# A macaron block on one core: the first pair's high part in products of 256 columns, the second flag read ahead of unit 6, queues reordered

## The chip, the core and the metric

The kernel runs on one core of a Trainium2 chip. Metric is the device time in microseconds (us) of one execution; the median of a few runs is given. The core has a matrix engine (TensorE, PE in the profile; its weight loads are PEld), VectorE (DVE), ScalarE (ACT), GpSimd (POOL) and SyncE (SP), which here issues every DMA. Each engine works through its own list of instructions in the order in which they are written, and waits at semaphores for the others.

## The reference

Four sequences of 256 tokens, 256 wide, in fp32. Cut to what is computed:

```python
def _L0_ffn_ref(x, wq_gate, s_gate, wq_up, s_up, wq_down, s_down):   # 256 -> 704 -> 256
    gate = silu(x @ ((wq_gate - 128) * s_gate[:, None]).T)
    up = x @ ((wq_up - 128) * s_up[:, None]).T
    return (gate * up) @ ((wq_down - 128) * s_down[:, None]).T

def _hgrn_forward(x, Wi, Wf, Wg, g_norm_weight, Wo):
    gate = sigmoid(x @ Wf.T)
    i_in = silu(x @ Wi.T) * (1 - gate)
    o = scan(o[t] = gate[t] * o[t-1] + i_in[t])                      # along the sequence
    g = x @ Wg.T
    out = g * rsqrt(mean(g * g) + 1e-5) * g_norm_weight * silu(o)
    return out @ Wo.T

x = x + 0.5 * ffn(layernorm(x))
x = x + hgrn(layernorm(x))
x = x + 0.5 * ffn(layernorm(x))
```

The weights of the ffn are integers, held as int32.

## The kernel before

**Precision.** TensorE multiplies in fp32r, which keeps fewer bits than fp32. So each activation is split in two: a high part, the value rounded to fp32r (`xt_hi`, `hp` first half), and a low part, the rest (`xt_lo`, `hp` second half). ScalarE casts the high part out of PSUM or SBUF, and VectorE or GpSimd subtracts it from the value to get the low one. A product is a high product and a low product, summed in PSUM. Integer weights minus 128 are exact in fp32r here. That this holds is found at run time: ScalarE sums the squares of each piece of the weights (`check_squares`), GpSimd takes the maximum (`check`, line 342), and TensorE's sequencer loads it as a number (`load_flag`, line 1250). Three flags are read so: 0 for the first pieces, 1 for the gate and up weights, 2 for the down weights. Behind each a branch (`pe.If`) leaves out the products for the weights' low part.

**Tiles.** 1024 tokens are eight tiles of 128, four pairs of 256 (a pair is a sequence), two groups of 512. `xn` is the normalised x, TensorE transposes it (`transposes`, line 1040) into `xt_ps`, and the high and low parts are taken from there. One gate or up product of 128 outputs by 512 tokens is a unit; eleven units make one group of one ffn, numbered 0 to 10, gate and up in turn. `ring` (four PSUM banks) and `pair_ps` (two) take them. ScalarE applies silu to the gate (line 491), VectorE multiplies with up into `h32` (line 743), then come `h_high` and `h_lo`, and `down` (line 1166) makes a pair of output tiles, evacuated and scaled into `delta` (line 802) and added to x (`add_ffn`, lines 809 and 367).

**The first units.** Units 0 to 5 of the first group are the early ones: their products start with pair 0 alone, while the weights and pair 1 are still coming. `early_high(p, m)` is the high product of pair p for unit m, 256 columns (line 1068); `early_high_tile(t, m)` is the same for one tile of pair 0, 128 columns (line 1094). `early_low(p, m)` gives the low product, of pair 1 only one half; after flag 0, `early_end(m)` gives the other half and says that unit m is done:

```python
def early_low(p, m):
    if m == 0:
        if p == 0:
            pe.wait_ge(first_lo, 1)
        pe.wait_ge(xt_lo_ready, p + 1)
```

From unit 6 on, `gate_up_high` (line 1125) and `gate_up_low` (line 1131) take 512 columns, with the branch on flag 1 ahead of the low product.

**Order.** There is no scheduler: each engine's list is written out by hand, step by step, and tables say which engine takes a step that two can do (`ADD_BY_DVE`, `H_LO_BY_DVE` by number of the h chunk, `AT_LO_BY_DVE`), and in which order the attention units come (`ATTN_ORDER`). SyncE issues all loads at the start, in one order that both kernels share: the two tiles of pair 0, weights and x in turn, then w_down and the attention weights.

**Around the start.** VectorE takes the statistics of a pair of x (`layer_stats`, line 689), which waits for the load of that pair, aggregates them (`layer_variance`, lines 694 and 696), GpSimd raises them to the power -0.5 (`layer_rstd`, line 354), and VectorE or ScalarE normalises. `layer_shift` (line 723) prepares ScalarE's normalising (line 468). `xt_low(s, p)` (line 730) is the low part of pair p of stage s, `low(i)` (line 763) the low part of piece i of the weights, which only the branches use. `cast_down` and `low_down` are the same for w_down.

**Attention.** Three units for each pair of tokens: forget gate, input, g. VectorE scans; `sum_of_squares`, `mean_square` and `out_rms` make the rms of g; `gated_high`, `gated_lo` split the gated output; `out_pair` (line 1062) multiplies with Wo.

Of the kernel before, what the change touches and what calls it, by code (L numbers as in the profile page):

```python
# [50 lines left out]
PIECES = (2, 2, 2, 3, 2)  # L51
# [3 lines left out]
GATES = 3  # L55
# [12 lines left out]
ATTN_ORDER = ((0, 0), (0, 1), (0, 2), (1, 0), (1, 1), (1, 2), (2, 0), (2, 1), (2, 2), (3, 0), (3, 1), (3, 2))  # L68
# [5 lines left out]
def macaron_kernel(nc, x_in, w_gu_in, w_down_in, scales_in, s_down_in, w_attn_in, out):  # L74
    with ExitStack() as ctx:
# [218 lines left out]
        def _(pool):  # L294
# [96 lines left out]
            layer_rstd(0, 2)  # L391
            cast(4)
            check(1)
# [15 lines left out]
            add_ffn(0, 2)  # L409
            sum_of_squares(0)  # L410
            layer_rstd(1, 2)
            gated_lo(0)
            out_rms(0)
            layer_rstd(1, 3)
            gated_lo(1)
            out_rms(1)
            layer_rstd(2, 0)
# [3 lines left out]
            out_rms(2)  # L421
            gated_lo(3)
            out_rms(3)
            layer_rstd(2, 2)
# [3 lines left out]
            h_lo(1, 1, 2)  # L428
            add_ffn(1, 0)
            h_lo(1, 1, 3)  # L430
            add_ffn(1, 2)

        @block.scalar
        def _(act):
# [142 lines left out]
            h_high(0, 0, 0)  # L577
            normalise(0, 3)
            silu_gate(0, 0, 3)
# [4 lines left out]
            h_high(0, 0, 2)  # L584
            silu_gate(0, 0, 5)
            h_high(0, 0, 3)
            silu_gate(0, 1, 0)
            h_high(0, 0, 4)
            check_squares(len(PIECES))
# [11 lines left out]
            attn_weights_high(GATES)  # L601
            normalise(1, 0)
            xt_high(1, 0)
            h_high(0, 1, 2)
            silu_gate(0, 1, 4)
            h_high(0, 1, 3)
            silu_gate(0, 1, 5)
            h_high(0, 1, 4)
            h_high(0, 1, 5)
            tail_copy(0, 1)  # L610
            tanh_of_f(0)
            forget_gate(0)
            silu_of_i(0)
            normalise(1, 1)
            square_of_g(0)
            silu_of_o(0)
            xt_high(1, 1)
            normalise(1, 2)
            tanh_of_f(1)
            gated_high(0)  # L620
            forget_gate(1)
            xt_high(1, 2)
# [17 lines left out]
            square_of_g(3)  # L640
            xt_high(2, 0)
            xt_high(2, 1)
            silu_of_o(3)
            gated_high(3)
            silu_gate(1, 0, 0)
            silu_gate(1, 0, 1)
            normalise(2, 2)
            h_high(1, 0, 0)
            h_high(1, 0, 1)
            silu_gate(1, 0, 2)  # L650
            xt_high(2, 2)
            normalise(2, 3)
            silu_gate(1, 0, 3)
            h_high(1, 0, 2)
            xt_high(2, 3)
            silu_gate(1, 0, 4)
            silu_gate(1, 0, 5)
            h_high(1, 0, 3)
            silu_gate(1, 1, 0)
            h_high(1, 0, 4)  # L660
            silu_gate(1, 1, 1)
            silu_gate(1, 1, 2)
            h_high(1, 0, 5)
            tail_copy(1, 0)
            silu_gate(1, 1, 3)
            h_high(1, 1, 0)
            h_high(1, 1, 1)
            h_high(1, 1, 2)
            h_high(1, 1, 3)
            silu_gate(1, 1, 4)  # L670
# [6 lines left out]
        def _(dve):  # L677
# [225 lines left out]
            h_product(0, 0, 2)  # L903
            xt_low(0, 2)
# [111 lines left out]
        def _(pe):  # L1016
# [275 lines left out]
            gu_bits = load_flag(1)  # L1292
# [139 lines left out]
```

## Time and profile before

| | |
|---|---|
| median of 3 runs | 105.59 us (105.57 to 105.93) |
| the profiled execution | 105.35 us, span 103.3 us |
| TensorE busy | 98.9 us, 96% of the span |
| weight loads | 90.3 us, 87% |
| VectorE | 82.5 us, 80% |
| ScalarE | 72.6 us, 70% |
| GpSimd | 45.6 us, 44% |
| granted clock of TensorE | 1.00, that is 2.4 GHz |

The span runs from the first to the last instruction. The table of busy times says which engine is full. The waits say what each engine stood still for. The timeline has single instructions: start, duration, engine, line, what is written from what, and in brackets the idle time before it. TensorE's own busy time is the end of a model, since products overlap; the starts of products and weight loads are read instead. Waits of TensorE's sequencer appear as "issue".

### The profile page before, as it was taken

What the parts mean: (1) busy time and instruction counts of PE and PEld (TensorE: products, weight loads), DVE (VectorE), ACT (ScalarE), POOL (GpSimd) and SP (SyncE); (2) the same over time, 40 slices, a digit from 0 to 9 for tenths busy, and PEclk for the clock granted to TensorE, in tenths of its full rate; (3) what the DMA queues carried; (4) which work ended last, traced back from release to release, by engine and by line L of the source; (5) the groups of instructions that cost most, each with busy time, mean ns of one, the idle gap of its engine ahead of it and who ended that gap; (6) DMA issues with size and microseconds to landing.
All of it is one profiled execution on the core that took longest, in us unless ns stands there. A gap on an engine that the chain in (4) does not pass through costs nothing.

```text
span 103.3 us, 2004 instructions
## 1 busy us (share of the span) xinstructions
PE 98.9 (96%) x660; PEld 90.3 (87%) x660; DVE 82.5 (80%) x191; ACT 72.6 (70%) x132; POOL 45.6 (44%) x55
## 2 busy tenths in 40 slices
PE   5999999999999999999999999999999999999980
PEld 5989968787889899999999999889877888989970
DVE  0498999988996987999599997994957965879761
ACT  5298999999894797747779398746877856757000
POOL 3223959752659464540904825254650000455040
PEclk9999999999999999999999999999999999999999
DMA  2999970000000000000000000000000000003025
GB/s 80 290 357 374 319 303 13 0 0 3 6 3 0 6 0 0 0 6 0 0 0 0 6 0 0 0 0 6 3 0 0 0 6 0 0 6 102 24 84 196
DMA packets 3515, 5.67 MB, mean 55 GB/s; under 512 B 432, under 2 KB 2608, under 8 KB 3376
## 3 DMA queue, kind: packets, MB, share of 16 engines
q1 hardware_dynamic: 3504, 5.51, 15.6%
q8 instruction: 8, 0.13, 0.5%
q14 instruction: 3, 0.02, 0.1%
HBM read 4.46 MB, written 1.05 MB: 53 GB/s over the span
## 4 chain that ended last, share of the span: by engine, by line
PE 96%; DVE 1%; issue 0%
PE pair_ps L1166 20%; PE ring L1131 17%; PE ring L1062 17%; PE ring L1125 17%; PE pair_ps L1062 7%; PE xt_ps L1040 5%; PE pair_ps L1020 5%; PE ring L1068 3%; PE pair_ps L1068 2%; PE xt_ps L1166 1%; PE ring L1094 1%; PE xt_ps L1030 1%; DVE delta L869 0%; DVE x L876 0%; DVE zeros L879 0%
## 5 line engine op out<-in xcount | busy, mean ns | idle before, releaser
L1131 PE MATMUL ring<-xt_lo,w_gu 128*128 128x512 f32 x76 | 24.2, 399 | 0.3 <-issue 0.3
L1125 PE MATMUL ring<-xt_hi,w_gu 128*128 128x512 f32 x76 | 23.7, 393 | 0.0
L361 POOL TENSOR_TENSOR hp<-h,hp 128x512 fp32r<-128x512 f32 x11 | 15.4, 1413 | 18.8 <-ACT hp L500 18.8
L1166 PEld LDWEIGHTS pair_ps<-w_dn,hp 128*128 128x128 f32 x165 | 21.0, 191 | 1.1 <-issue 0.4
L1166 PE MATMUL pair_ps<-w_dn,hp 128*128 128x256 f32 x165 | 21.9, 285 | 0.0
L743 DVE SCALAR_TENSOR_TENSOR h<-ring,scales,silu_g 128x512 f32<-128x512 f32 (+1 forms) x23 | 17.2, 747 | 3.4 <-ACT silu_g L491 2.8
L491 ACT ACTIVATE silu_g<-ring,scales 128x512 f32<-128x512 f32 (+1 forms) x23 | 15.6, 685 | 5.1 <-PE ring L1131 5.1
L1125 PEld LDWEIGHTS ring<-xt_hi,w_gu 128*128 128x128 f32 x76 | 14.0, 188 | 3.0
L1131 PEld LDWEIGHTS ring<-xt_lo,w_gu 128*128 128x128 f32 x76 | 13.3, 189 | 3.1 <-issue 1.1
L468 ACT ACTIVATE xn<-x,shift,rstd 128x256 f32<-128x256 f32 x20 | 10.9, 595 | 4.8 <-DVE shift L723 4.8
L1062 PE MATMUL ring<-xt_hi,w_at_hi 128*128 128x256 f32 x48 | 14.0, 291 | 0.0
L1062 PE MATMUL ring<-xt_hi,w_at_lo 128*128 128x256 f32 x48 | 13.6, 283 | 0.0
L1062 PE MATMUL ring<-xt_lo,w_at_hi 128*128 128x256 f32 x48 | 13.6, 282 | 0.0
L354 POOL TENSOR_TENSOR rstd<-var_eps,neg_half 128x2 f32<-128x2 f32 x12 | 9.1, 758 | 9.8 <-DVE var_eps L696 9.6
L500 ACT CAST hp<-h 128x512 fp32r<-128x512 f32 x20 | 12.2, 618 | 1.2 <-DVE h L743 1.1
L689 DVE BATCH_NORM_STATS2 stats<-x 128x6 f32<-128x256 f32 x24 | 9.1, 418 | 2.3 <-DMA x<-x_in 2.0
L373 POOL TENSOR_TENSOR hp<-state,hp 128x512 fp32r<-128x512 f32 x4 | 5.2, 1289 | 11.6 <-ACT hp L559 11.6
L730 DVE TENSOR_TENSOR xt_lo<-xt_ps,xt_hi 128x512 fp32r<-128x512 f32 x11 | 7.5, 688 | 2.5 <-ACT xt_hi L475 2.2
L1062 PEld LDWEIGHTS ring<-xt_hi,w_at_hi 128*128 128x128 f32 x48 | 9.2, 191 | 0.2 <-issue 0.2
L1062 PEld LDWEIGHTS ring<-xt_lo,w_at_hi 128*128 128x128 f32 x48 | 9.2, 191 | 0.0
L1062 PEld LDWEIGHTS ring<-xt_hi,w_at_lo 128*128 128x128 f32 x48 | 9.2, 191 | 0.0
L753 DVE TENSOR_TENSOR hp<-h,hp 128x512 fp32r<-128x512 f32 x9 | 7.6, 841 | 1.3 <-ACT hp L500 1.2
(86 smaller groups left out, 168.5 us busy)
## 6 DMA issues: line engine op xcount, KB each, us to landing
w_gu_raw<-w_gu_in SPq DMA_DIRECT2D x4, 256.0 KB, 3.7
w_at_raw<-w_attn_in SPq DMA_DIRECT2D x1, 1024.0 KB, 10.3
x<-x_in SPq DMA_DIRECT2D x3, 256.0 KB, 3.8
w_dn_raw<-w_down_in SPq DMA_DIRECT2D x1, 768.0 KB, 7.0
out<-x SPq DMA_DIRECT2D x3, 256.0 KB, 2.2
w_gu_raw<-w_gu_in SPq DMA_DIRECT2D x1, 384.0 KB, 5.4
x<-x_in SPq DMA_DIRECT2D x2, 128.0 KB, 2.1
out<-x SPq DMA_DIRECT2D x2, 128.0 KB, 1.9
```

The lines of the kernel that those rows point to most:

```text
L354: pool.tensor_tensor(rstd[:, pair_tiles(p)], var_eps[:, pair_tiles(p)], neg_half[:, :], ALU.pow).then_inc(rstd_ready, 1)
L361: pool.tensor_tensor(hp[:, FULL + c, cols], h32[:, n % SLOTS, :], hp[:, c, cols].bitcast(F32), ALU.subtract).then_inc(h_lo_by_pool, 1)
L468: last = act.activation(xn[:, t, :], x[:, t, :], ACT.Identity, bias=shift[:, t:t + 1], scale=rstd[:, t:t + 1])
L491: act.activation(silu_g[rows(c), n % SLOTS, :], row(bank(u))[src, :], ACT.Silu, scale=scales[src, c:c + 1]).then_inc(silu_ready, 1)
L500: act.copy(hp[:, c, cols], h32[:, n % SLOTS, :]).then_inc(h_hi_ready, 1)
L689: dve.bn_stats(stats[:, t, :], x[:, t, :]).then_inc(stats_done, 1)
L743: dve.scalar_tensor_tensor(out=h32[r, n % SLOTS, :], in0=row(bank(u))[r, :], scalar=scales[r, HC + c:HC + c + 1], in1=silu_g[r, n % SLOTS, :],
L753: dve.tensor_tensor(lo, h32[r, n % SLOTS, :], hi.bitcast(F32), ALU.subtract).then_inc(h_lo_by_dve, 1)
L1062: last = pe.matmul(ps, w, v, start=(j == 0), stop=(j == len(parts) - 1))
L1125: pe.matmul(row(bank((f, g, m))), w_gu[:, m, k, :], xt_hi[:, k, cols], start=(k == 0), stop=False)
L1131: last = pe.matmul(row(bank((f, g, m))), w_gu[:, m, k, :], xt_lo[:, k, cols], start=False, stop=(k == KD - 1))
L1166: last = pe.matmul(ps, hp[:, part, cols], w_dn[:, c, :], start=(part == 0), stop=(part == HPARTS - 1))
```

## The change

The change has three parts in words: units 0 and 1 take the high part of pair 0 in products of 256 columns instead of two of 128; the second flag is read before the high product of unit 6 instead of behind it; and steps on all four computing engines stand in another order or go to another engine. The work is the same otherwise.

The tables and the start of each list:

```diff
-ADD_BY_DVE = ((0, 0), (0, 1), (0, 3), (1, 1))
-H_LO_BY_DVE = (2, 4, 5, 10, 11, 14, 15, 16, 17, 18, 19, 22, 23)
+ADD_BY_DVE = ((0, 0), (0, 2), (0, 3), (1, 1), (1, 2))
+H_LO_BY_DVE = (3, 4, 5, 7, 8, 10, 11, 17, 18, 20, 21, 22, 23)
-AT_LO_BY_DVE = (0, 3)
+AT_LO_BY_DVE = ()
-ATTN_ORDER = ((0, 0), (0, 1), (0, 2), (1, 0), (1, 1), ...
+ATTN_ORDER = ((0, 0), (0, 1), (0, 2), (1, 1), (1, 0), ...
...
@@ GpSimd
+            check(1)
             cast(4)
-            check(1)
             layer_rstd(0, 3)
             cast_down(1)
             h_lo(0, 0, 0)
             h_lo(0, 0, 1)
-            cast_down(0)
-            h_lo(0, 0, 3)
+            h_lo(0, 0, 2)
             check(2)
+            attn_weights_low(0)
             attn_weights_low(1)
-            attn_weights_low(2)
             layer_rstd(1, 0)
             h_lo(0, 1, 0)
-            h_lo(0, 1, 1)
-            h_lo(0, 1, 2)
+            attn_weights_low(2)
+            add_ffn(0, 1)
             h_lo(0, 1, 3)
...
@@ ScalarE
             tail_copy(0, 0)
+            silu_gate(0, 1, 1)
             attn_weights_high(0)
-            attn_weights_high(1)
-            silu_gate(0, 1, 1)
+            silu_gate(0, 1, 2)
             h_high(0, 1, 0)
             h_high(0, 1, 1)
+            attn_weights_high(1)
             attn_weights_high(2)
-            silu_gate(0, 1, 2)
...
@@ VectorE
             layer_variance(0, 2)
+            layer_stats(0, 3)
             xt_low(0, 1)
-            layer_stats(0, 3)
             layer_shift(0, 2)
+            low(2)
             layer_variance(0, 3)
-            low(2)
             low(0)
             h_product(0, 0, 0)
+            h_product(0, 0, 1)
             layer_shift(0, 3)
-            h_product(0, 0, 1)
             low(3)
+            h_product(0, 0, 2)
+            h_product(0, 0, 3)
             low(4)
-            h_product(0, 0, 2)
             xt_low(0, 2)
-            h_product(0, 0, 3)
             xt_low(0, 3)
+            cast_down(0)
             h_product(0, 0, 4)
...
@@ TensorE
-            early_high_tile(0, 0)
-            early_high_tile(1, 0)
-            early_high_tile(0, 1)
-            early_high_tile(1, 1)
+            early_high(0, 0)
+            early_high(0, 1)
...
             early_high(1, 3)
+            early_high(1, 4)
+            early_high(1, 5)
             early_low(1, 0)
             early_low(1, 1)
             early_low(1, 2)
-            early_high(1, 4)
             early_low(1, 3)
-            early_high(1, 5)
             early_low(1, 4)
             early_low(1, 5)
             head_bits = load_flag(0)
...
             early_end(4)
+            early_end(5)
             transposes(0, 2)
-            early_end(5)
+            gu_bits = load_flag(1)
             gate_up_high(0, 0, 6)
-            gu_bits = load_flag(1)
             gate_up_low(0, 0, 6, gu_bits)
...
-            down(0, 2, dn_bits)
+            down_begin(0, 2)
             attn_unit(0, 2)
+            down_end(0, 2, dn_bits)
...
+            attn_unit(1, 1)
             attn_unit(1, 0)
-            attn_unit(1, 1)
...
-            gate_up_high(1, 0, 3)
+            gate_up_low(1, 0, 2, gu_bits)
+            gate_up(1, 0, 3, gu_bits)
+            gate_up_high(1, 0, 4)
             out_pair(3)
```

Later in the lists steps change places in the same way (the second ffn's h products and low parts, the sums of squares go to GpSimd, two more low parts of the first ffn to VectorE).

In the instructions the change looks as follows at three places. The lines of the new kernel are up to two higher on VectorE.

VectorE's list at the low part of pair 1 (`xt_lo` out of `xt_ps`), in the kernel before:

```order
L694 BN_AGGR mean_var<-stats 128x2 x2
L696 TENSOR_SCALAR var_eps<-mean_var 128x2
L730 TENSOR_TENSOR xt_lo<-xt_ps,xt_hi 128x2x256
L689 BN_STATS stats<-x 128x6 x2
L723 TENSOR_SCALAR shift<-mean_var,rstd 128x1 x2
```

and now:

```order
L696 BN_AGGR mean_var<-stats 128x2 x2
L698 TENSOR_SCALAR var_eps<-mean_var 128x2
L691 BN_STATS stats<-x 128x6 x2
L732 TENSOR_TENSOR xt_lo<-xt_ps,xt_hi 128x2x256
L725 TENSOR_SCALAR shift<-mean_var,rstd 128x1 x2
```

The two statistics of x, those of pair 3, have moved ahead of the subtraction.

TensorE's list from the high products of pair 1 to the first flag (`max_sq` is what the flags are read from), in the kernel before:

```order
L1068 MATMUL ring<-xt_hi,w_gu 128x256 x8
L1068 MATMUL ring<-xt_lo,w_gu 128x256 x3
L1068 MATMUL pair_ps<-xt_hi,w_gu 128x256 x2
L1068 MATMUL ring<-xt_lo,w_gu 128x256
L1068 MATMUL pair_ps<-xt_hi,w_gu 128x256 x2
L1068 MATMUL pair_ps<-xt_lo,w_gu 128x256 x2
L1250 TENSOR_LOAD max_sq
```

and now:

```order
L1068 MATMUL ring<-xt_hi,w_gu 128x256 x8
L1068 MATMUL pair_ps<-xt_hi,w_gu 128x256 x4
L1068 MATMUL ring<-xt_lo,w_gu 128x256 x4
L1068 MATMUL pair_ps<-xt_lo,w_gu 128x256 x2
L1250 TENSOR_LOAD max_sq
```

All twelve high products of pair 1 stand ahead of the low ones now; six low products are left between the first of them and the flag, where ten products were.

TensorE's list behind the first flag, from the products that close units 0 to 5 to the branch of unit 6, in the kernel before:

```order
L1068 MATMUL ring<-xt_lo,w_gu 128x256 x4
L1068 MATMUL pair_ps<-xt_lo,w_gu 128x256
L1040 MATMUL xt_ps<-ident,xn 128x128 x4
L1068 MATMUL pair_ps<-xt_lo,w_gu 128x256
L1125 MATMUL ring<-xt_hi,w_gu 128x512 x2
L1250 TENSOR_LOAD max_sq
L1250 ISA x2
L1147 COMPARE_AND_BRANCH
```

and now:

```order
L1068 MATMUL ring<-xt_lo,w_gu 128x256 x4
L1068 MATMUL pair_ps<-xt_lo,w_gu 128x256 x2
L1040 MATMUL xt_ps<-ident,xn 128x128 x4
L1250 TENSOR_LOAD max_sq
L1250 ISA x2
L1125 MATMUL ring<-xt_hi,w_gu 128x512 x2
L1147 COMPARE_AND_BRANCH
```

The load of the second flag stands between the transposes and the high product of unit 6; only the branch is left between that unit's high and low products.

## Rows read from the trace of the kernel before

**Rows 1.** The page's busy table: engine, busy us (share of the span), instructions

```profile
PE 98.9 (96%) x660; PEld 90.3 (87%) x660; DVE 82.5 (80%) x191; ACT 72.6 (70%) x132; POOL 45.6 (44%) x55
```

**Rows 2.** The waits, weight loads (PEld): who waited for whom, us, times, longest

```profile
PEld ring L1131 <- issue: 1.1, 3, 0.7
PEld pair_ps L1166 <- issue: 0.4, 1, 0.4
```

**Rows 3.** Timeline, TensorE, 6 to 13 us: start, us, engine, line, out<-in, count

```profile
6.56 1.21 PE L1094 MATMUL ring<-xt_hi,w_gu 128*128 128x128 f32 x8
...
7.61 0.68 PE L1068 MATMUL ring<-xt_hi,w_gu 128*128 128x256 f32 x4
...
9.09 0.60 PE L1040 MATMUL xt_ps<-ident,xn 128*128 128x128 f32 x4
...
12.63 0.64 PE L1068 MATMUL ring<-xt_lo,w_gu 128*128 128x256 f32 x4
```

**Rows 4.** Timeline, TensorE at unit 6, and the weight loads at 19.9

```profile
13.85 0.70 PE L1125 MATMUL ring<-xt_hi,w_gu 128*128 128x512 f32 x2
14.80 0.73 PE L1131 MATMUL ring<-xt_lo,w_gu 128*128 128x512 f32 x2 [0.25 <-issue]
15.37 0.62 PE L1125 MATMUL ring<-xt_hi,w_gu 128*128 128x512 f32 x2
...
19.90 0.30 PEld L1131 LDWEIGHTS ring<-xt_lo,w_gu 128*128 128x128 f32 x2 [0.23 <-issue]
```

**Rows 5.** TensorE's sequencer by line: the value load, and the branch behind flag 0

```profile
L1250 PEldq TENSOR_LOAD <-max_sq x3: 302/311/492, 11.1 to 24.9; - x3
...
L1113 PEldq COMPARE_BRANCH  x1: 366/366/366, 12.0 to 12.0; - x1
```

**Rows 6.** Timeline, VectorE, 10 to 20 us

```profile
10.34 0.69 DVE L730 TENSOR_TENSOR xt_lo<-xt_ps,xt_hi 128x512 fp32r<-128x512 f32 x1 [0.23 <-ACT xt_hi L475]
10.95 0.74 DVE L689 BATCH_NORM_STATS2 stats<-x 128x6 f32<-128x256 f32 x2
...
13.73 0.75 DVE L743 SCALAR_TENSOR_TENSOR h<-ring,scales,silu_g 128x512 f32<-128x512 f32 x1 [0.24 <-ACT silu_g L491]
...
18.91 0.69 DVE L730 TENSOR_TENSOR xt_lo<-xt_ps,xt_hi 128x512 fp32r<-128x512 f32 x1
```

**Rows 7.** The load of x for pair 3: its issue; its size and us to landing

```profile
5.03 0.43 SPq L265 DMA_DIRECT2D x<-x_in  x1
...
x<-x_in SPq DMA_DIRECT2D x1, 256.0 KB, 5.5
```

**Rows 8.** Timeline, ScalarE: the first casts of xt_hi, the first silu

```profile
6.14 0.69 ACT L480 CAST xt_hi<-xt_ps 128x256 fp32r<-128x256 f32 x2 [0.20 <-PE xt_ps L1030]
...
13.01 1.27 ACT L491 ACTIVATE silu_g<-ring,scales 128x512 f32<-128x512 f32 x2
```

**Rows 9.** Timeline, GpSimd and VectorE at 89 us: two subtractions that overlap

```profile
89.22 1.30 POOL L361 TENSOR_TENSOR hp<-h,hp 128x512 fp32r<-128x512 f32 x1 [12.83 <-ACT hp L500]
...
89.40 1.67 DVE L753 TENSOR_TENSOR hp<-h,hp 128x512 fp32r<-128x512 f32 x1
```

**Rows 10.** Timeline, 26 to 34 us: GpSimd, VectorE's add, ScalarE's normalising, the transposes

```profile
26.81 1.58 POOL L349 TENSOR_TENSOR w_at_lo<-w_at_raw,w_at_hi 128x512 fp32r<-128x512 f32 x1 [1.93 <-ACT w_at_hi L521]
...
28.73 0.69 DVE L809 TENSOR_TENSOR x<-x,delta 128x512 f32<-128x512 f32 x1
...
31.88 1.09 ACT L468 ACTIVATE xn<-x,shift,rstd 128x256 f32<-128x256 f32 x2 [0.93 <-DVE shift L723]
...
33.52 0.60 PE L1040 MATMUL xt_ps<-ident,xn 128*128 128x128 f32 x4
```

**Rows 11.** Timeline, VectorE: a step over half of w_down

```profile
23.74 0.95 DVE L776 SCALAR_TENSOR_TENSOR w_dn_lo<-w_dn_raw,w_dn 128x768 fp32r<-128x768 int32 x1
```

**Rows 12.** Timeline at 75 us: ScalarE's normalising of pair 3, TensorE's transposes of it

```profile
75.59 1.09 ACT L468 ACTIVATE xn<-x,shift,rstd 128x256 f32<-128x256 f32 x2 [0.59 <-DVE shift L723]
...
77.48 0.60 PE L1040 MATMUL xt_ps<-ident,xn 128*128 128x128 f32 x4
```

More of the change, by code:

```diff
@@ L421, in _ @@
             out_rms(2)
+            sum_of_squares(3)
             gated_lo(3)
+            layer_rstd(2, 2)
             out_rms(3)
[L424 removed]
             h_lo(1, 0, 0)
@@ L427, in _ @@
             h_lo(1, 0, 1)
-            h_lo(1, 1, 2)
+            h_lo(1, 0, 2)
+            h_lo(1, 0, 3)
+            h_lo(1, 0, 4)
+            h_lo(1, 1, 1)
             add_ffn(1, 0)
-            h_lo(1, 1, 3)
-            add_ffn(1, 2)
         @block.scalar
@@ L614, in _ @@
             normalise(1, 1)
+            silu_of_o(0)
             square_of_g(0)
-            silu_of_o(0)
             xt_high(1, 1)
+            attn_weights_high(GATES)
+            gated_high(0)
             normalise(1, 2)
             tanh_of_f(1)
-            gated_high(0)
+            xt_high(1, 2)
             forget_gate(1)
-            xt_high(1, 2)
             silu_of_i(1)
@@ L925, in _ @@
             ffn_evac(0, 1)
-            add_ffn(0, 1)
+            h_lo(0, 1, 1)
             xt_low(1, 0)
+            h_product(0, 1, 4)
+            h_lo(0, 1, 2)
             layer_stats(1, 1)
-            h_product(0, 1, 4)
             h_product(0, 1, 5)
+            layer_variance(1, 1)
             h_lo(0, 1, 4)
+            scale_w_o()
             h_lo(0, 1, 5)
-            layer_variance(1, 1)
-            attn_weights_low(GATES)
             gate_input(0)
             layer_shift(1, 1)
+            scan(0)
             ffn_evac(0, 2)
-            scan(0)
+            add_ffn(0, 2)
             layer_stats(1, 2)
+            xt_low(1, 1)
             layer_variance(1, 2)
-            xt_low(1, 1)
+            gated_output(0)
             layer_shift(1, 2)
             ffn_evac(0, 3)
-            gated_output(0)
             add_ffn(0, 3)
+            read_mean_square(0)
             layer_stats(1, 3)
-            read_mean_square(0)
             layer_variance(1, 3)
             xt_low(1, 2)
+            layer_shift(1, 3)
             gate_input(1)
-            layer_shift(1, 3)
             scan(1)
             attn_evac(0)
-            sum_of_squares(1)
             gated_output(1)
+            read_mean_square(1)
             layer_stats(2, 0)
             xt_low(1, 3)
-            read_mean_square(1)
             layer_variance(2, 0)
@@ L975, in _ @@
             attn_evac(2)
-            read_mean_square(3)
             layer_stats(2, 2)
             h_product(1, 0, 0)
+            read_mean_square(3)
             layer_variance(2, 2)
+            h_product(1, 0, 1)
             layer_shift(2, 2)
             attn_evac(3)
-            h_product(1, 0, 1)
             layer_stats(2, 3)
             layer_variance(2, 3)
+            layer_shift(2, 3)
             h_product(1, 0, 2)
-            layer_shift(2, 3)
+            h_product(1, 0, 3)
             xt_low(2, 2)
-            h_product(1, 0, 3)
             xt_low(2, 3)
             h_product(1, 0, 4)
-            h_lo(1, 0, 2)
             h_product(1, 0, 5)
-            h_lo(1, 0, 3)
             h_product(1, 1, 0)
+            h_lo(1, 0, 5)
             h_product(1, 1, 1)
-            h_lo(1, 0, 4)
-            h_lo(1, 0, 5)
+            h_lo(1, 1, 0)
             h_product(1, 1, 2)
-            h_lo(1, 1, 0)
             h_product(1, 1, 3)
-            h_lo(1, 1, 1)
+            h_product(1, 1, 4)
+            h_lo(1, 1, 2)
+            h_lo(1, 1, 3)
             ffn_evac(1, 0)
-            h_product(1, 1, 4)
             h_product(1, 1, 5)
@@ L1371, in _ @@
             gate_up(1, 1, 5, gu_bits)
-            gate_up_high(1, 1, 6)
+            gate_up(1, 1, 6, gu_bits)
+            gate_up(1, 1, 7, gu_bits)
+            gate_up(1, 1, 8, gu_bits)
+            gate_up_high(1, 1, 9)
             down_begin(1, 0)
-            gate_up_low(1, 1, 6, gu_bits)
-            gate_up(1, 1, 7, gu_bits)
-            gate_up_high(1, 1, 8)
+            gate_up_low(1, 1, 9, gu_bits)
+            gate_up_high(1, 1, 10)
             down_end(1, 0, dn_bits)
-            gate_up_low(1, 1, 8, gu_bits)
-            gate_up(1, 1, 9, gu_bits)
-            gate_up(1, 1, 10, gu_bits)
+            gate_up_low(1, 1, 10, gu_bits)
             down(1, 1, dn_bits)
```

70 lines of the change are left out of this document (33 added, 37 removed).

## The prediction

> **What bounds the kernel now.** I read the busy table first: TensorE is busy for 98.9 of 103.3 us [rows 1]. So every microsecond in which a product starts late is a microsecond of time, and an edit on VectorE, ScalarE or GpSimd counts only through a product that waits for it. Busy time hides short waits, because the ends of products are modelled; so I went on to the waits of the weight loads. Before low products of 512 columns they have three gaps without a releaser, 1.1 us in all, and one of 0.4 before a down product [rows 2]. Nothing else in that view is over 0.2, but for the start. The steady rhythm shows what is normal: four products of 256 columns take 0.52 us (7.61 to 8.13, where the low products start), about 0.12 each [rows 3]; two of 512 take 0.46.
>
> The gap of 0.7 is at the second flag, one of 0.23 at the first low product of the second group of tokens (19.90) [rows 4], that of 0.4 at the first down product. The flag is the large one: the high product of unit 6 starts at 13.85 and its low product at 14.80, where 0.46 to 0.54 would do, and the next 0.57 (to 15.37) is 0.11 over the rhythm [rows 4]. That is the reading of a value by TensorE's sequencer: a load of 302 to 492 ns, register work of about 150, a check, then a branch [rows 5]. In the same first 20 us VectorE has hardly a hole: from the product at 13.73 to the end of the xt_lo subtraction at 19.60 it idles 0.13 us (one subtraction starts at 18.91, after 18.78) [rows 6]. So here two engines are full, and a gain on TensorE can be lost to VectorE.
>
> **The 256-column products.** Eight products of 128 columns take 1.05 us (6.56 to 7.61) [rows 3]; four of 256 take 0.48 to 0.52. But they must now wait for both halves of xt_hi, whose second cast ends at 6.14+0.69 = 6.83 [rows 8], and start at about 6.98, against 6.56. So the products after them start at 6.98+0.50 = 7.48 instead of 7.61. The gain is 0.13 to 0.16, and the transposes of pair 1 move from 9.09 to 8.94 [rows 3].
>
> **What VectorE does with it.** Here the reorder costs. Statistics of pair 3 now stand ahead of the xt_lo subtraction of pair 1. The load of x for pair 3 is issued at 5.03 and takes 5.5 us: it lands at 10.5 [rows 7]. In the kernel before, VectorE started that subtraction at 10.34 and took up the statistics at 10.95, when the data had landed [rows 6]. Now it stands idle until 10.54, spends 0.66 (10.95 to 11.61, where the next starts, at 0.74 with its tail) on the statistics, and subtracts from 11.20 to 11.89, against 11.03: 0.86 late.
>
> Who waits: the low products of pair 1, and behind them, on TensorE's sequencer, the first flag. Two pairs of high products are pulled ahead of the low ones and cover part: from 10.47-0.16 twelve products fill to 11.75, so the stall of the products themselves is about 0.25. The flag chain is worse. In the kernel before, it ran from the end of the subtraction (11.03) to the end of the branch at 12.04+0.37 = 12.40 [rows 5, 6], 1.37 us, and the products behind it, due at 12.63 anyway [rows 3], did not feel it. Now it starts at 11.89 and ends at 13.26, or at 13.07 if its load takes the 0.30 of the other two instead of 0.49. The products that close units 0 to 5 then start at 13.13 to 13.33 instead of 12.63: 0.50 to 0.70 late.
>
> ScalarE's first silu follows unit 0 by 0.38 (12.63 to 13.01) [rows 3, 8]: 13.48 to 13.68. (The normalising ahead of it, whose shift follows the subtraction, ends near 13.3.) VectorE's first h product came 0.72 after that silu started (13.73) [rows 6]: now 14.20 to 14.40. From there to the last xt_lo of the group VectorE has the same nine steps in another order, 5.87 us less the idle 0.13 and the overlap at that hole, 5.66: 19.86 to 20.06, against 19.60, **0.26 to 0.46 late**.
>
> **What TensorE does with it.** The second flag is now read before the high product of unit 6; its chain lies beside six closing products and four transposes, and the low product needs only the branch, which the high product covers. Price of the old place: 0.95-0.54 = 0.41 plus 0.11 after it, **0.52 gone** [rows 4]. The late close of 0.50 to 0.70 eats this: unit 7 starts at 15.3 to 15.5, against 15.37. Then the low product of unit 0 of the second group waits for that last xt_lo. Its weights were loaded at 19.90, 0.30 after 19.60 [rows 4]; now 20.16 to 20.36. So TensorE is 0.26 to 0.46 late there, and both gains are spent before it.
>
> At the first down product 0.06 to 0.08 comes back: its wait at 25.7 for VectorE is met in time, and the third flag's chain holds it by nearly as much. The cast of half of w_down goes from GpSimd to VectorE, where a step of as many elements takes 0.95 [rows 11]; it stands before the fifth h product, which unit 2 of the second group needs: 20.0+0.9+0.74 = 21.6, due at about 21.7. I take 0 of 0 to 0.15. With the two I get 0.18 to 0.38 late plus that, 0.3 in the middle.
>
> **The rest of the reorder** I cost at nothing. The down product of pair 2 is split round an attention unit, units (1,0) and (1,1) change places, the last output pair moves behind two more half units. The nearest edge is that last one: the output is 0.63 us later, and the normalising of pair 3 ended at 75.59+1.09 = 76.68 for transposes at 77.48 [rows 12], 0.80 ahead; the stage's own work on VectorE, moved ahead of other products, gives some of it back, and 0.2 to 0.5 is left. In other places I find 0.3 to 0.9. If such a cover is gone, the price is what is missing, a few tenths each. Below nothing there is little: the gaps of rows 2 are all that could go, and the large ones are dealt with above.
>
> **A rule against the change.** When VectorE's subtraction h_lo met one on GpSimd, which had started 0.18 earlier (89.22 for 1.30), it took 1.67, until 0.55 after GpSimd's end; alone such a step of 128x512 takes 0.69 [rows 9, 10]. The Trainium skill (SBUF — State Buffer, section "Who interferes with whom") says why: a VectorE instruction with two SBUF inputs and a GpSimd instruction that reads SBUF share a port pair under an exclusive lock, and the second to issue blocks until the first is done. The trace agrees, with that 1.67. Without the rule the sum is the 0.3 above; with it the next case comes in.
>
> **Rivals.**
> 1. *The port collides at x + delta of pair 0* (slower). VectorE adds at 28.73; GpSimd's subtraction for the attention weights ran at 26.81 [rows 10]. The change gives GpSimd one such subtraction more ahead of it and puts ScalarE's casts, which it needs, behind two silus. I work out GpSimd's second subtraction at about 28.8 and VectorE's add at 28.75 to 28.95: a tie. If GpSimd is first, the add ends at about 30.3 instead of 29.5, the normalising (31.88+1.09 = 32.97 before) [rows 10] ends at about 33.9, and the transposes at 33.52 [rows 10], by then due at 33.8, start at about 34.1. It decides from 0.1 us of order: 0.3 more, 106.2, and up to 0.4 above if h_lo collides again at 34 to 37. For: the tie. Against: in the kernel before this place has no wait.
> 2. *Both gains land* (faster): 0.13 to 0.16 and 0.52 in full, 104.9. For: TensorE is busy 96%. Against: VectorE's dense stretch ends in a wait of TensorE. It would need an xt_lo that is 0.5 earlier than 19.60, or a landing before 10.0.
> 3. *The statistics find their data*: if the landing came early or the wait were hidden, the close comes at about 12.5 and xt_lo at 19.4, a gain of about 0.2: 105.4.
> 4. *The terms cancel*: the 0.52 and the 0.13 pay for the late xt_lo exactly, or the order binds nowhere: 105.6.
>
> **How the numbers follow.** The profiled execution took 105.35 around its span of 103.3; the sum is made against it and gives 105.65. The median of the runs is 105.59, 0.24 above, so the forecast is 105.59+0.3 = 105.9. Chances: forecast 0.45 (own range 105.7 to 106.1), rival 1 0.27, rival 2 0.08, rival 3 0.13, rival 4 0.07. The bound of what a measurement can tell is 0.5%, 0.53 us: 105.06 and 106.12. Faster: rival 2 and a little, 0.10. Slower: two thirds of rival 1 and a tail of the forecast (the cast, pair 3), 0.27. Same: 0.63. The range 105.1 to 106.5 leaves out rival 2 and the worst of rival 1.
>
> **What would show it.** Right: an idle of about 0.4 on VectorE before the statistics of pair 3, ended by a DMA; the xt_lo subtraction of pair 1 ending near 11.9; the closing products near 13.2; no gap between the high and low product of unit 6; the weight load near 20.2 after a gap. Wrong: closing products before 12.7 (then rivals 2 or 3), or a gap of weight loads near 34 (rival 1). A wait anywhere after 40 us would be a cover that I took to hold.

## The result

The changed kernel is slower: 106.35 us in the median of 14 executions (105.90 to 108.08) against 105.81 for the kernel before in the same runs. The ratio is 1.0055, with an interval of 1.0032 to 1.0079; that is 0.58 us, 0.34 to 0.84. The forecast was 105.9 against 105.59, a loss of 0.3.

Its executions lie further apart than those of the kernel before. Measured once more at the end (run after_again), twelve of them went from 105.39 to 107.27, with a median of 106.65, and 17 of the kernel before from 105.36 to 106.51, with 105.90. The ratio given there is 1.0011 (0.9971 to 1.0050), no loss that can be told from nothing, but the comparison leaves out whatever is over 1.5% above a kernel's fastest execution, here four of the twelve. Over all executions of that run the medians lie 0.75 us apart. The experiments connect a part of this spread with the loss.

### The profile page after: what moved, and what is told of

It reads as the page before. It is cut to its first block, busy times and chain, and to the rows that moved or that the text cites. A ratio compares the mean times of both kernels' runs of the same rounds, so it can differ in the third digit from the quotient of the medians.

```text
span 103.9 us, 1981 instructions
## 1 busy us (share of the span) xinstructions
PE 99.2 (95%) x656; PEld 90.5 (87%) x656; DVE 83.2 (80%) x189; ACT 71.9 (69%) x132; POOL 48.2 (46%) x57
## 4 chain that ended last, share of the span: by engine, by line
PE 90%; DVE 5%; ACT 1%; issue 1%; POOL 1%; DVEq 0%
PE pair_ps L1166 17%; PE ring L1062 17%; PE ring L1125 16%; PE ring L1131 15%; PE pair_ps L1062 7%; PE pair_ps L1020 5%; PE xt_ps L1040 5%; PE ring L1068 4%; PE pair_ps L1068 2%; DVE x L811 2%; PE xt_ps L1166 1%; ACT xn L470 1%; PE xt_ps L1030 1%; DVE stats L691 1%; POOL rstd L354 1%
## 5 line engine op out<-in xcount | busy, mean ns | idle before, releaser
L477 ACT CAST xt_hi<-xt_ps 128x512 fp32r<-128x512 f32 x11 | 6.4, 586 | 2.4 <-PE xt_ps L1040 2.4
```

## The profile after

The profiled execution took 106.18 us, its span is 103.9. The busy table, and of the waits of the weight loads those that answer to [rows 2] with one that is new:

```profile
PE 99.2 (95%) x656; PEld 90.5 (87%) x656; DVE 83.2 (80%) x189; ACT 71.9 (69%) x132; POOL 48.2 (46%) x57
```

```profile
PEld ring L1131 <- issue: 0.9, 3, 0.5
PEld xt_ps L1040 <- ACT xn L470: 0.7, 1, 0.7
PEld pair_ps L1166 <- issue: 0.6, 2, 0.4
```

The longest gap ahead of a low product is now 0.5 instead of 0.7, and it stands elsewhere. A wait of 0.7 for ScalarE's normalising is new. To place the loss, I take the start of the same products in both profiles (before, after, difference):

| product | before | after | later |
|---|---|---|---|
| first high product of pair 1 | 10.47 | 10.93 | 0.46 |
| unit 7, group 1 | 15.37 | 15.30 | -0.07 |
| unit 1, group 2 | 20.48 | 20.70 | 0.22 |
| low product of unit 5, group 2 | 27.67 | 28.05 | 0.38 |
| transposes of the second stage | 33.52 | 34.35 | 0.83 |
| output of pair 2 | 64.95 | 65.62 | 0.67 |
| first product of the last down pair | 97.48 | 98.08 | 0.60 |

**The first 0.46 is not the change.** TensorE's first products, on zeros, are the same 22 in both kernels and start at the same 1.04. Timeline of TensorE, first of the kernel before, then of the changed one (start, us, instructions):

```profile
3.76 1.90 PE L1020 MATMUL pair_ps<-zeros 128*128 128x128 f32 x10
5.69 0.73 PE L1030 MATMUL xt_ps<-ident,xn 128*128 128x128 f32 x4
```

```profile
3.77 2.34 PE L1020 MATMUL pair_ps<-zeros 128*128 128x128 f32 x10
5.90 1.06 PE L1030 MATMUL xt_ps<-ident,xn 128*128 128x128 f32 x4
```

Ten products took 1.90 in the one and 2.34 in the other. From start to start they are 0.213 us apart at first and 0.112 later, about half, as between the two levels of 1.2 and 2.4 GHz. The step came at 5.04 before and at 6.75 here, while the granted clock reads 1.00 in both; so it isn't shown that the clock is what changes. The late start goes with this step and not with the change: three runs below that keep the shorter products of 128 columns (only_stats, three, hybrid), and in which the step came at about 7.0, start pair 1 at 11.02 to 11.08.

**Then the places of the forecast.** VectorE, TensorE and the weight load at the second group, to be read against [rows 3, 4, 6]:

```profile
9.93 0.18 DVE L698 TENSOR_SCALAR var_eps<-mean_var 128x2 f32<-128x2 f32 x1
10.12 0.75 DVE L691 BATCH_NORM_STATS2 stats<-x 128x6 f32<-128x256 f32 x2
10.79 0.69 DVE L732 TENSOR_TENSOR xt_lo<-xt_ps,xt_hi 128x512 fp32r<-128x512 f32 x1
...
12.37 0.64 PE L1068 MATMUL ring<-xt_lo,w_gu 128*128 128x256 f32 x4
...
13.09 0.64 PE L1068 MATMUL ring<-xt_lo,w_gu 128*128 128x256 f32 x4
...
14.30 0.70 PE L1125 MATMUL ring<-xt_hi,w_gu 128*128 128x512 f32 x2
14.84 0.63 PE L1131 MATMUL ring<-xt_lo,w_gu 128*128 128x512 f32 x2
15.30 0.62 PE L1125 MATMUL ring<-xt_hi,w_gu 128*128 128x512 f32 x2
...
20.13 0.30 PEld L1131 LDWEIGHTS ring<-xt_lo,w_gu 128*128 128x128 f32 x2 [0.52 <-issue]
```

The statistics found their data: there is no wait in front of them. The subtraction started 0.03 after xt_hi (10.76), and the closing products (13.09) follow the low ones in rhythm, six of them in 0.72. The stall of unit 6 is gone (0.54 from high to low product). The low product of unit 0 in the second group waits for its xt_lo until 20.13. Counted from the first high product of pair 1, unit 1 of the second group comes 0.24 earlier than before (9.77 us behind it instead of 10.01). So up to here this execution is the prediction's third rival, statistics that find their data, which was priced at a gain of about 0.2.

**And a collision at 29 us**, the first rival ([rows 10] before):

```profile
28.98 1.29 POOL L349 TENSOR_TENSOR w_at_lo<-w_at_raw,w_at_hi 128x512 fp32r<-128x512 f32 x1 [0.83 <-ACT w_at_hi L523]
...
29.05 1.76 DVE L811 TENSOR_TENSOR x<-x,delta 128x512 f32<-128x512 f32 x1
...
33.21 1.09 ACT L470 ACTIVATE xn<-x,shift,rstd 128x256 f32<-128x256 f32 x2 [2.89 <-DVE shift L725]
...
34.35 0.66 PE L1040 MATMUL xt_ps<-ident,xn 128*128 128x128 f32 x4 [0.29 <-ACT xn L470]
```

GpSimd was 0.07 earlier; the add took 1.76 instead of 0.69, and the transposes stood at 34.35, 0.92 behind the low product at 33.43, where 0.46 is the rhythm.

So this execution shows a late start that is no part of the change, a small gain behind it, and a collision. None of them is the step on which the forecast rested. Whether this is the usual execution is what the runs had to tell.

## The experiments

Ratios are to the kernel before, measured on the same chip between the runs of each kernel.

**First four: each part by itself.**

*stats_back*, the reorder on VectorE undone:

```diff
-            layer_stats(0, 3)
             xt_low(0, 1)
+            layer_stats(0, 3)
```

> The changed kernel with VectorE's statistics of pair 3 back behind the xt_lo subtraction of pair 1. Theory A (as forecast, VectorE waits for the landing of pair 3 in most executions, though not in the one profiled): xt_lo of pair 1 follows its xt_hi at once, the closing products come up to 0.5 earlier, and 0.2 to 0.3 us come back, to 0.2 to 0.4 above the kernel before. Theory B (the data is there by the time xt_hi is, and what was late in the profiled execution was TensorE's own start): within 0.1 of the changed kernel, 0.5 to 0.6 above the kernel before. In the profile: theory A a start of that subtraction within 0.3 of the end of the cast, theory B the same start as in the changed kernel to 0.1.

Measured: 0.9977 (0.9950 to 1.0004), 105.64 us. By the two ratios that is 0.8 us less than the changed kernel, more than either theory had. Theory A has the place right, with some three times its price; B falls. The profile of this run does not show where the gain comes from: its closing products start 2.15 behind pair 1, as in that of the changed kernel (2.16). And at 29 us VectorE was first in it, so a part of the 0.8 may be the collision that did not happen. What the step costs by itself is left to only_stats below.

*port_free*:

```diff
             attn_weights_low(0)
-            attn_weights_low(1)
             layer_rstd(1, 0)
+            attn_weights_low(1)
             h_lo(0, 1, 0)
```

> The changed kernel with one edit: GpSimd takes the second attention weight's low part behind layer_rstd(1, 0) instead of ahead of it, so that nothing on GpSimd overlaps VectorE's x + delta of pair 0. Theory A (the two meet at a lock): the add takes 0.69 us instead of 1.76, the normalising of (1, 0) ends about 1 us earlier, the transposes at 34 lose their wait of 0.46, and the time falls by 0.4 to 0.5 against the changed kernel, to 0.0 to 0.2 above the kernel before. Theory B (the loss lies in the first 20 us, and the wait at 34 only stands where slack would be found later): less than 0.15 comes back, 0.4 or more above the kernel before.

Measured: 1.0161 (1.0123 to 1.0199), slower still. The add took 0.69, from 29.61, and the transposes lost their wait, as theory A says; but GpSimd's work had been put off to where it is waited for. Its subtractions then stood back to back, and VectorE's own subtractions met them. At the first attention unit TensorE waited for VectorE's xt_lo, which ended at 37.21 behind an h_lo that had taken 1.80 beside GpSimd's step; the last attention weight's low part was done at 36.06. A second wait, of 0.79 at 43.40, was for an h_lo:

```profile
34.76 1.30 POOL L349 TENSOR_TENSOR w_at_lo<-w_at_raw,w_at_hi 128x512 fp32r<-128x512 f32 x1
...
34.80 1.80 DVE L755 TENSOR_TENSOR hp<-h,hp 128x512 fp32r<-128x512 f32 x1
36.53 0.68 DVE L732 TENSOR_TENSOR xt_lo<-xt_ps,xt_hi 128x512 fp32r<-128x512 f32 x1
...
37.27 0.19 PEld L1062 LDWEIGHTS ring<-xt_hi,w_at_hi 128*128 128x128 f32 x1 [0.81 <-issue]
```

So the edit tells nothing of the time that the collision costs. Its profile tells something else, since its first 25 us are those of the changed kernel:

```profile
8.78 0.75 DVE L691 BATCH_NORM_STATS2 stats<-x 128x6 f32<-128x256 f32 x2 [0.39 <-DMA x<-x_in]
...
10.29 0.82 POOL L309 TENSOR_SCALAR w_gu<-w_gu_raw 128x768 fp32r<-128x768 int32 x1
...
10.32 0.83 DVE L698 TENSOR_SCALAR var_eps<-mean_var 128x2 f32<-128x2 f32 x1
11.05 0.74 DVE L691 BATCH_NORM_STATS2 stats<-x 128x6 f32<-128x256 f32 x2
11.71 0.67 DVE L732 TENSOR_TENSOR xt_lo<-xt_ps,xt_hi 128x512 fp32r<-128x512 f32 x1
...
13.01 0.40 PE L1068 MATMUL pair_ps<-xt_lo,w_gu 128*128 128x256 f32 x2
13.73 0.74 PE L1068 MATMUL ring<-xt_lo,w_gu 128*128 128x256 f32 x4 [0.32 <-issue]
```

Here is the stall of the forecast, with another cause. VectorE's var_eps, two numbers a partition and 0.18 us in the changed kernel's profile, took 0.83, until GpSimd's cast of weight piece 3 was over. GpSimd had started 0.03 earlier; in the profiles of the two kernels VectorE was first. Behind it came the statistics (0.66) and then the subtraction, which ended at 12.38 instead of 11.48, and 1.35 later the closing products, 0.72 behind the start of two products that need 0.24. The Trainium skill (SBUF — State Buffer, section "Who interferes with whom") has the rule: a VectorE tensor_scalar can enter a mode that takes both ports, and then it and a GpSimd instruction exclude each other, whichever comes second. These two rows agree. Which of the two is second can't be read from the starts alone: in stats_back the same step started 0.12 ahead of the cast, and was held all the same.

```profile
9.91 0.97 DVE L698 TENSOR_SCALAR var_eps<-mean_var 128x2 f32<-128x2 f32 x1
...
10.02 0.83 POOL L309 TENSOR_SCALAR w_gu<-w_gu_raw 128x768 fp32r<-128x768 int32 x1
```

The first of port_free's rows says why var_eps came to stand beside the cast. The statistics of pair 2, which var_eps needs, had waited 0.39 for their load; in the profiles of the two kernels they had no such wait, and var_eps started at 9.93 and 9.94.

*only_flag* and *only_256*, both on the kernel before:

```diff
+            gu_bits = load_flag(1)
             gate_up_high(0, 0, 6)
-            gu_bits = load_flag(1)
```

```diff
-            early_high_tile(0, 0)
-            early_high_tile(1, 0)
-            early_high_tile(0, 1)
-            early_high_tile(1, 1)
+            early_high(0, 0)
+            early_high(0, 1)
```

> The kernel before with one edit on TensorE: the value of the second flag is loaded ahead of the high product of unit 6. Theory A (VectorE's dense stretch binds: the forecast): the 0.4 to 0.5 at unit 6 go, but the first low product of the second group still waits for the xt_lo subtraction that ends at 19.48 to 19.60; 0.05 to 0.15 us faster than the kernel before. Theory B (the low part moves up with TensorE): 0.4 to 0.5 faster. In the profile unit 7 should start near 14.9 instead of 15.37 by either, and the weight load of the first low product near 19.8 (A) or near 19.45 (B).

> The kernel before with one edit: units 0 and 1 take the first pair's high part in four products of 256 columns instead of eight of 128. By the forecast the products behind them come 0.13 to 0.16 earlier, and at most as much is won; since ScalarE's first silu stands behind its own normalising and VectorE's stretch is full, 0 to 0.1 us is left at the end. The rival, that the wait for the second half of xt_hi costs more than the shorter products give, would make it 0.1 to 0.3 slower. The pace of TensorE's first products (0.213 apart at first, 0.112 later) changes at 5.0 us in one execution and at 6.8 in another; if that is chance, the profile here shows it at any place in between, whatever the edit.

Measured: only_flag 0.9954 (0.9930 to 0.9977), only_256 0.9992 (0.9971 to 1.0014). The 256-column products are worth nothing that can be measured. The second flag is worth 0.5 us, theory B's gain. Yet its profile shows theory A's mark:

```profile
15.36 0.62 PE L1125 MATMUL ring<-xt_hi,w_gu 128*128 128x512 f32 x2
...
20.09 0.30 PEld L1131 LDWEIGHTS ring<-xt_lo,w_gu 128*128 128x128 f32 x2 [0.41 <-issue]
```

Unit 7 came no earlier than before, the first products of pair 1 having started 0.18 later, and the weight load waited for VectorE. Counted from those products to the first of the last down pair, only_flag took 86.90 us, the kernel before 87.01 and only_256 87.26. So 0.1 to 0.4 of the gain is in the profiles, and the rest isn't settled. Part of the answer is that the profile of the kernel before, 105.35, is better than its usual execution: var_eps was not held there, and was in only_flag (0.83) and only_256.

**Second four: the links of the chain.** If the loss is var_eps behind the cast, then the statistics, then the first flag, to take out any one should win it back, and the one moved step should bring it about in the kernel before.

*after_flag0*, on the changed kernel:

```diff
+            head_bits = load_flag(0)
             early_low(1, 0)
...
-            head_bits = load_flag(0)
             rest_of_early(head_bits)
```

> The changed kernel with one edit on TensorE: the value of the first flag is loaded ahead of the low products of pair 1 instead of behind them. Theory A (the xt_lo subtraction of pair 1 is late, and the chain of the first flag, some 1.2 to 1.4 us of load, register work and branch, starts only behind it): with the load done beforehand only the branch is left; the closing products start within 0.9 of the end of that subtraction or at once behind the low products, and 0.4 to 0.6 us come back, to 0.0 to 0.2 above the kernel before. Theory B (the closing products wait for something else, or the loss lies elsewhere): within 0.15 of the changed kernel, 0.4 to 0.7 above the kernel before.

Measured: 0.9976 (0.9961 to 0.9992), 0.8 us less than the changed kernel. In its profile var_eps was held (0.53) and the subtraction later still, and yet:

```profile
11.91 0.67 DVE L732 TENSOR_TENSOR xt_lo<-xt_ps,xt_hi 128x512 fp32r<-128x512 f32 x1
...
12.63 0.74 PE L1068 MATMUL ring<-xt_lo,w_gu 128*128 128x256 f32 x4 [0.22 <-DVE xt_lo L732]
...
13.45 0.64 PE L1068 MATMUL ring<-xt_lo,w_gu 128*128 128x256 f32 x4
```

The low products waited 0.22 for it, and the closing ones followed 0.87 behind its end (12.58), where port_free needed 1.35. At 29 us VectorE was first here too, so not all of the 0.8 need be the flag's.

*after_rstd*, on the changed kernel:

```diff
             check(0)
-            cast(3)
             layer_rstd(0, 2)
+            cast(3)
```

> The changed kernel with one edit on GpSimd: layer_rstd(0, 2) stands ahead of the cast of weight piece 3 instead of behind it, so that the cast can't start until VectorE's var_eps of pair 2 is done. Theory A (in most executions that cast starts first, and var_eps, 0.17 us alone, is held until it ends, 0.6 to 0.8 late, and the statistics and the xt_lo subtraction behind it): var_eps takes 0.17 to 0.2 in every profile, the subtraction ends 0.5 to 0.7 after the cast of xt_hi, and 0.3 to 0.6 us come back against the changed kernel. Theory B (the subtraction waits for the landing of pair 3): no change against the changed kernel, 0.4 to 0.7 above the kernel before, and an idle of VectorE ahead of the statistics that a DMA ends.

Measured: 1.0001 (0.9978 to 1.0025), 0.57 us less than the changed kernel. Its profile:

```profile
10.09 0.17 DVE L698 TENSOR_SCALAR var_eps<-mean_var 128x2 f32<-128x2 f32 x1
...
10.86 0.67 DVE L732 TENSOR_TENSOR xt_lo<-xt_ps,xt_hi 128x512 fp32r<-128x512 f32 x1
...
28.91 1.29 POOL L349 TENSOR_TENSOR w_at_lo<-w_at_raw,w_at_hi 128x512 fp32r<-128x512 f32 x1 [0.83 <-ACT w_at_hi L523]
...
28.97 1.77 DVE L811 TENSOR_TENSOR x<-x,delta 128x512 f32<-128x512 f32 x1
```

The lock at 10 us is gone, the one at 29 is there. Its twelve times fall in two groups of six, 105.31 to 105.61 and 106.08 to 106.48, with nothing between; the profiled execution, 106.10, is of the upper one. That fits the collision, which cost 0.46 at 34 us, but only one of the twelve was seen, so it isn't shown.

*only_stats*, the kernel before with VectorE's step alone:

```diff
+            layer_stats(0, 3)
             xt_low(0, 1)
-            layer_stats(0, 3)
```

> The kernel before with one edit on VectorE: the statistics of pair 3 stand ahead of the xt_lo subtraction of pair 1. Theory A (this step alone makes most of the loss, through the first flag's chain): 0.4 to 0.9 us slower than the kernel before, the closing products up to 0.7 later behind a gap that stands between the low products of pair 1 and them; least where var_eps is not held by GpSimd's cast. Theory B (the step costs only together with the early high products or with the rest of the reorder): within 0.2 of the kernel before.

Measured: 1.0058 (1.0038 to 1.0077). The one step makes a loss of 0.6. Its profile is of its fastest execution (105.94) and shows the forecast's own cause, small:

```profile
10.38 0.75 DVE L689 BATCH_NORM_STATS2 stats<-x 128x6 f32<-128x256 f32 x2 [0.27 <-DMA x<-x_in]
...
13.17 0.68 PE L1068 MATMUL ring<-xt_lo,w_gu 128*128 128x256 f32 x4
```

VectorE waited 0.27 for the landing. The closing products at 13.17 follow the low ones (12.93) in rhythm, so here it cost nothing.

*three*, on the kernel before: the edits of only_flag, after_flag0 and after_rstd together.

> The kernel before with three edits: the second flag's value is loaded ahead of the high product of unit 6 (alone 0.4 faster in the first runs), the first flag's ahead of the low products of pair 1, and layer_rstd(0, 2) stands ahead of GpSimd's cast of weight piece 3. Theory A (the lock of var_eps and the first flag's chain cost something in the kernel before too): 0.6 to 0.9 faster than the kernel before. Theory B (the kernel before has the slack to hide both, since its low products cover them): 0.3 to 0.5 faster, as with the second flag alone.

Measured: 0.9938 (0.9915 to 0.9961); a second time, as three_again, 0.9965 (0.9931 to 0.9999). Together that is no clear gain over the second flag alone.

**Last: what the rest of the reorder is worth.** *after_mended* is the changed kernel with stats_back, after_flag0 and after_rstd; *hybrid* is three up to the last attention pair and the changed kernel's order from there; *three_again* and *after_again* repeat.

> The changed kernel with its first 13 us mended in three ways: statistics of pair 3 back behind the xt_lo subtraction of pair 1, the first flag's value loaded ahead of the low products of pair 1, and layer_rstd(0, 2) ahead of GpSimd's cast of piece 3. Theory A (the rest of the reorder is worth nothing or costs a little, between 20 and 35 us): 0.2 to 0.4 faster than the kernel before, no better than the second flag alone, and behind the kernel before with the same repairs. Theory B (the rest of the reorder is a gain, hidden by the loss at the start): 0.6 or more faster.

> The kernel before with the three edits of the run named three, and from the last attention pair on (some 59 us) the order and the tables of the changed kernel. In the profiles the changed kernel makes up 0.2 to 0.3 us on the kernel before between 64 and 98 us, at the output of pair 2, which waited for GpSimd. Theory A (that part of the reorder is a gain of its own): 0.1 to 0.3 faster than three. Theory B (it was only slack that a later start leaves): the same as three to 0.1.

> The kernel before with the three edits, unchanged from its first run, for the comparison on one chip: 0.4 to 0.8 faster than the kernel before.

> The changed kernel once more, unchanged, for a second profile. Theory A (its loss comes of places that tie: var_eps against GpSimd's cast of piece 3 at 10 us, x + delta against GpSimd's subtraction at 29 us): 0.3 to 0.8 slower than the kernel before again, with single runs spread over 1 us or more; the profile shows at least one of two marks, a var_eps of 0.5 us or more with a gap ahead of the closing products, or an x + delta of some 1.7 us with a gap ahead of the transposes at 34. Theory B (the loss is one fixed step): neither mark, and the same time in nearly every run.

Measured: after_mended 0.9956 (0.9931 to 0.9980), hybrid 0.9973 (0.9948 to 0.9998). Neither is told apart from three or from only_flag. For the first this is about theory A, for the second B, though A's gain of 0.1 to 0.3 us lies inside the interval: the rest of the reorder is worth nothing to within about 0.4%. All four beat the kernel before, by 0.3 to 0.6%, and the changed one by more; the simplest is the kernel before with the second flag read ahead.

after_again (its times stand in the first section) caught both marks of theory A in one execution, of 107.25, next to the slowest of its twelve: a var_eps of 0.53 with a gap ahead of the closing products, and the add of 1.76 at 30.14, GpSimd having started at 30.07.

```profile
9.39 0.75 DVE L691 BATCH_NORM_STATS2 stats<-x 128x6 f32<-128x256 f32 x2 [0.41 <-DMA x<-x_in]
...
10.93 0.53 DVE L698 TENSOR_SCALAR var_eps<-mean_var 128x2 f32<-128x2 f32 x1
...
14.08 0.74 PE L1068 MATMUL ring<-xt_lo,w_gu 128*128 128x256 f32 x4 [0.35 <-issue]
```

Here too the statistics of pair 2 had waited for their load, 0.41 (in after_flag0 0.52). That wait put var_eps at 10.93, and the lock added 0.36 to it. In the two profiles with the moved step and no such wait, after and only_stats, var_eps took 0.18 and 0.19. That isn't a rule: stats_back had no such wait either, and var_eps was held.

Six profiles are of kernels that keep the changed order at 29 us. In three GpSimd was first, by 0.06 to 0.07 (after, after_rstd, after_again), in three VectorE, by 0.06 to 0.13 (stats_back, after_flag0, after_mended), and then GpSimd paid, for which nobody waited. That of stats_back:

```profile
28.99 1.79 POOL L349 TENSOR_TENSOR w_at_lo<-w_at_raw,w_at_hi 128x512 fp32r<-128x512 f32 x1 [0.83 <-ACT w_at_hi L523]
...
28.93 0.69 DVE L811 TENSOR_TENSOR x<-x,delta 128x512 f32<-128x512 f32 x1
```

## Why the prediction came out as it did

- **Where the loss arises: right.** VectorE's statistics ahead of the subtraction, then the first flag's chain, then the closing products. The first step alone, on the kernel before, costs 0.6; undoing it in the changed kernel, or taking the flag's chain off the path, gives 0.8 back, of which the collision at 29 us may be a part.
- **Why the subtraction is late: wrong.** "Now it stands idle until 10.54", for the landing of pair 3. That wait was 0 in the profiled execution, in port_free and in after_again, and 0.27 in only_stats. Where the subtraction was late, in port_free and after_again, two other things held VectorE: the statistics of pair 2 waited 0.39 and 0.41 for their own load, which the prediction didn't weigh, and var_eps behind them was locked out by GpSimd's cast and lost another 0.66 and 0.36. The prediction weighed the lock at x + delta and did not look for it here, though [rows 6] begin just behind the place: in the profile of before VectorE was first, by 0.02 (9.94 against 9.96), and so a step of 0.18 gave no sign of it. after_rstd shows that the cast has a part in the loss: with it moved behind var_eps, 0.57 comes back. How often pair 2 lands late isn't known, since only the profiled executions show it.
- **How late: about right where it happens.** By the forecast's numbers the closing products start 2.82 to 3.02 behind the first products of pair 1 (13.13 to 13.33 against 10.31). Measured: 2.75 in port_free and 3.07 in after_again, just outside on either side, but 2.16 in the profiled execution, as in the kernel before. The chain of 1.18 to 1.37 took 1.35 and 1.38. (A slip in the sum: 0.38 behind the closing products is 13.51 to 13.71, not 13.48 to 13.68; it changes nothing.) Counted from pair 1, unit 1 of the second group came 0.45 later than before in port_free and 0.77 in after_again, where the profiled execution had it 0.24 earlier. The prediction made one sum for every execution; the kernel has at least two kinds.
- **The 256-column products: there, but not in the time.** The forecast had 0.13 to 0.16. Where the first products changed pace late, the profiles show it: ScalarE's cast of weight piece 1 ended at 7.90 in after and in only_stats, and the products behind it started at 8.02 with the longer products and at 8.15 with the shorter ones. But they need that cast, and the prediction had followed TensorE alone: in port_free ScalarE waited for the load of piece 1, its cast ended at 7.97, and the products started at 8.03, whatever stood ahead of them. Over eight profiles with the longer products pair 1 started at 10.64 to 11.16, over six with the shorter ones at 10.47 to 11.08, and the time of only_256 is that of the kernel before to 0.3%.
- **The second flag: mechanism right, worth under-rated.** The stall at unit 6 went: from its high product to unit 7 it took 1.00 instead of 1.52, the forecast 0.52. That unit 7 started at 15.30, at the low edge of the forecast's 15.3 to 15.5, and the weight load stood at 20.13, where 20.16 to 20.36 was forecast, is luck. The forecast had a late close eat the gain; in this execution the close was not late, and the late start of 0.46 stood in its place. Alone this part is worth 0.5 us of the median, where "both gains are spent" had left nothing; a profile shows 0.1 to 0.4 of it.
- **Rival 1 came true in the profiled execution**, from 0.07 us of order, and at half as much again as its price: 0.46 at the transposes against "0.3 more". In the kernel before GpSimd's second subtraction starts 0.62 behind the add, so the change made the tie; three of the six profiles fell on either side of it. That it falls anew in each execution fits the two groups of after_rstd and isn't shown.
- **The covers held.** The cast of half of w_down on VectorE cost nothing (the h product behind it ended at 20.95, its unit started at 21.62), and the normalising of pair 3 ended at 77.74 for transposes at 78.23, 0.49 ahead, where 0.2 to 0.5 was forecast. One was overlooked: the maximum for the third flag took 0.80 on GpSimd instead of 0.53 beside VectorE's subtraction, and the low product behind the first down pair stood 0.16 later against the kernel before than unit 1 had (0.38 against 0.22).

The sum came out with the right sign and at about half the size (0.3 forecast, 0.58 measured). Part of that is luck: the late close has about the forecast size, but from another cause than the one named and only in some executions, and the collision adds to it in some. How the 0.58 divides between the two isn't settled.

## What to carry to other kernels

Before a step is moved ahead of another on VectorE, look at what GpSimd runs beside it: where two starts in the trace lie within 0.1 us, that one profile shows only one side of a tie, and the other is to be priced too. Ask as well which load, landing late, would bring two such steps together. Read a value on TensorE's sequencer as early as it is there; behind a wait its whole chain, 1.35 us here, lies on the path, and ahead of it only the branch. And when the times of a kernel begin to spread after a change, take more than one profile before giving the loss a cause.

## What the runs showed of the hardware

TensorE's first products run at half pace, and when this ends differs from execution to execution: 4.4 us or earlier (only_flag, only_256), 5.04 (before, port_free), 6.45 (stats_back), 6.75 (after), about 7.0 (only_stats), with identical products from 1.04 on and a granted clock of 1.00 throughout. The Trainium skill (TensorE: Matmul & The Clock Gate, section "Part 1: The HAM clock gate") says that the step moves from run to run of one kernel, by half a microsecond either way; these traces agree that it moves, but here it moved by over 2 us. The landing of the first weights differs as well: ScalarE's first sum of squares started at 4.60 in the profile of before and at 5.75 in only_256. The two together move the start of pair 1 by up to 0.7 us (10.47 to 11.16), more than the change itself is worth, so single profiles of such kernels are compared from a common product on, not from the start of the span.

A VectorE step of two numbers a partition can cost 0.83 to 0.97 instead of 0.17 when GpSimd's cast of a weight piece is under way, and it holds all of VectorE's list behind it. Beside GpSimd's maximum over the sums of squares it took 0.17 as ever (after_rstd, three).
